# The order of loads, stores and copies around a tiled softmax attention: four moves on SyncE, GpSimd, ScalarE and VectorE

## The chip, the cores and the metric

The kernel runs on one core of a Trainium2 chip. A core has five engines with instruction streams of their own: TensorE (PE in the profile, its weight loads PEld), VectorE (DVE), ScalarE (ACT), GpSimd (POOL) and SyncE (SP), which here does nothing but issue DMAs. Every stream runs in order, and streams wait for one another with semaphores. The metric is the device time of one launch in microseconds.

## The reference, cut to what matters

Two decoder blocks act on x, which is 64 sequences of 64 rows with 256 features. The first block is a channel attention against a context of the same shape and a quantised feed-forward layer; the second is a state-space cross term and a mixture of low-rank experts. The change touches the first attention alone:

```python
qk = jnp.einsum('bhdq,bhdl->bhql', qh, kh) * scale
sm = jax.nn.softmax(qk, axis=-1)
ret = jnp.einsum('bhql,bhdl->bhdq', sm, vh)
x = x + jnp.tanh(g_xattn[0]) * gamma * ret
```

Queries qh are the layer-normalised x, keys kh and values vh are the context. For each sequence, 8 heads of 8 rows each make a 256 x 256 score matrix with an inner dimension of 8.

## The kernel before, in words

The attention is worked off in 32 tiles; a tile holds two sequences, so 16 heads. `HEADS_ALL` is 512 heads in all. Queries and keys are each split into three bf16 parts, written to a scratch in DRAM (`parts_scratch`) and read back into `pack` in a layout in which six products of parts stand along the inner dimension. A pack has five buffers (`SLOTS`), the parts two, the context values `v_in` one (it holds two tiles).

For each head the kernel computes the scores twice. The first product s1 (L468) only serves to find the row maxima: DVE reduces it (L426, two heads at a time). The maxima are split in two by POOL, turned by PE (`turn_maxima`, L481), copied from PSUM to `neg_rows` by ACT (`copy_maxima`, L352), and loaded by SP as two more rows of the tile's pack (`load_maxima`, L171). The second product s2 (L463) then has the maximum already subtracted, and ACT takes its exponential (L377). The s1 product runs 43 heads (`LEAD`) ahead of the s2 product; PE issues one s2 and one s1 head per step, in order. Values times probabilities is L497.

The s2 scores go through three PSUM places in a ring. After the 14th head of a tile (head 13) the turned maxima of the tile after next take one place of this ring, so head 16, three places later, may be written only when ACT has copied those maxima.

Three streams have loops over rounds m, each round written for what surrounds tile m:

- SP, `sync`, L212 to L236: `load_maxima(m+1)`, `load_pack(m+4)` (four DMAs, L165; waits until the parts of that tile have landed in the scratch, and until the buffer's former tile is done), `store_parts(m+5)` (two DMAs, L151 and L152; waits for POOL's parts), and in even rounds, with j = m // 2, `store_inverse` (L192), `load_ratio` (numerators and factors, L199 and L202), `store_pv` (L180, and L184 for the denominators) and `load_values` (L143); in odd rounds `load_rows` (x and context, L139).
- POOL, `gpsimd`, L314 to L334: the split of a context tile and of a query tile into parts (L246 to L252; the query part waits for ACT's `normalize` of that tile), `split_maxima` (L283, L285), `copy_values` (L296, from `v_in` into the blocked layout that PE reads), `rate` (L265 to L270) and, in odd rounds, `add` (L310 and L312: numerator times factor, added to x).
- ACT, `scalar`: 16 exponentials per tile, with `normalize` (L342) behind the second, `copy_maxima` behind the last, and two copies of values from PSUM (L361).

SP issues all DMAs of the attention, but for eight weight loads that ACT issues in tiles 4 to 11. Before the first tile DVE fills five constant blocks of the packs with ones (`ones`, L406, 128 x 2048 bf16 each), takes statistics of the first five tiles, and computes the decay powers (L669 to L683); its first reduction of scores comes after that. `gain0` (L413) is a product that waits for ACT's tanh.

## Time and profile before

| | |
|---|---|
| time, median of 3 runs | 1307.99 us (1302.8 to 1309.16) |
| profiled execution | 1310.58 us, of which its span is 1308.9 us |
| first exponential to last exponential of the attention | 52.5 to 426.1 us |
| busy over the span | PE 91%, DVE 75%, ACT 54%, POOL 47% |
| mean granted TensorE clock | 0.978 |

The span is counted from the first to the last instruction of the execution. Busy shares are over the whole kernel, which has several stages: the attention takes the first third, where PE is busy 70 to 90% of the time, and the expert layers, where PE is busy all the time, take the rest.

### The profile page before, as it was taken

To read this page: it belongs to the slowest core of one execution; us is meant where nothing else is said; L and a number is where in the kernel's file an instruction comes from. 1 tells how busy PE (TensorE), PEld (TensorE's weight loads), DVE (VectorE), ACT (ScalarE), POOL (GpSimd) and SP (SyncE) were. 2 spreads that over 40 slices of the span, in tenths; PEclk is the share of its full clock that TensorE was granted. 3 is DMA by queue.
4 is the path that set the end of the run, shared out by engine and by line. 5 is a ranking of instruction groups with operands and counts; after the bars stand their busy time and mean duration, and the time that the engine had idled before them with its cause. 6 is when DMAs were issued, how large, how long until landed. Compare 5 with 4: busy or idle time off the path is not lost.

```text
span 1308.9 us, 23821 instructions
## 1 busy us (share of the span) xinstructions
PE 1189.1 (91%) x8650; PEld 564.4 (43%) x8724; DVE 982.0 (75%) x1816; ACT 710.8 (54%) x1226; POOL 616.0 (47%) x872
## 2 busy tenths in 40 slices
PE   0787888888889879999999999999999999999999
PEld 0232332333333434464454445446446446446445
DVE  6997797998989677875885785696687687677444
ACT  1387787888888737436425534624633643643220
POOL 6454666666643324623642651651561472353241
PEclk9998897999999969999999999999999999999999
DMA  6667777677663421001100100100100100010000
GB/s 172 179 181 206 192 207 195 206 195 196 177 164 126 141 64 25 25 1 33 33 1 25 41 1 25 42 1 17 30 20 17 25 25 17 17 33 1 18 1 17
DMA packets 103788, 101.05 MB, mean 77 GB/s; under 512 B 41719, under 2 KB 80632, under 8 KB 103416
## 3 DMA queue, kind: packets, MB, share of 16 engines
q1 hardware_dynamic: 102662, 96.89, 26.6%
q10 hardware_dynamic: 1010, 2.63, 0.8%
q8 instruction: 70, 1.15, 0.4%
q14 instruction: 46, 0.38, 0.1%
HBM read 60.70 MB, written 30.41 MB: 70 GB/s over the span
## 4 chain that ended last, share of the span: by engine, by line
PE 48%; DVE 24%; DMA 10%; issue 5%; SPq 5%; ACT 4%; POOL 4%; ACTq 0%; DVEq 0%; POOLq 0%
PE bank L1403 37%; DMA parts_scratch<-second 9%; DVE neg_max L426 6%; DVE sm L1024 4%; DVE st L1029 2%; PE bank L463 2%; PE bank L1494 2%; SPq L165 2%; ACT d L941 2%; POOL sm L768 1%; PE bank L497 1%; PE bank L1539 1%; PE bank L1514 1%; DVE main L1040 1%; DVE main L1047 1%
## 5 line engine op out<-in xcount | busy, mean ns | idle before, releaser
L1403 PE MATMUL bank<-main,area 128*128 128x512 bf16 x1983 | 445.7, 379 | 7.6 <-DVE main L1040 4.0
L426 DVE TENSOR_REDUCE neg_max<-bank 128x4 f32<-128x1024 f32 x256 | 299.5, 1212 | 48.2 <-PE bank L468 47.5
L377 ACT ACTIVATE main<-bank 128x512 f32<-128x512 f32 x512 | 280.7, 604 | 66.0 <-PE bank L463 62.0
L1403 PEld LDWEIGHTS bank<-main,area 128*128 128x128 bf16 x2016 | 196.1, 98 | 248.5 <-DVE main L1040 9.9
L463 PE MATMUL bank<-area 50*128 50x256 bf16 x1024 | 178.2, 282 | 48.6 <-DVE neg_max L426 16.4
L468 PE MATMUL bank<-area 48*128 48x256 bf16 x1024 | 177.6, 293 | 37.7 <-DMA area<-parts_scratch 22.1
L1403 PE MATMUL bank<-second,area 128*128 128x512 bf16 x826 | 198.2, 386 | 7.7 <-ACT main L878 3.4
L878 ACT ACTIVATE main<-bank 128x512 f32<-128x512 f32 x112 | 66.7, 596 | 222.9 <-PE bank L1403 222.9
L779 POOL TENSOR_TENSOR main<-main,second 128x512 f32<-128x512 f32 x56 | 72.7, 1298 | 215.0 <-issue 135.5
L497 PE MATMUL bank<-main,area 128*32 128x256 f32 x2048 | 171.2, 408 | 0.3 <-ACT main L377 0.3
L1040 DVE TENSOR_TENSOR main<-main,bank 128x512 f32<-128x512 f32 x112 | 76.9, 687 | 112.4 <-ACT main L878 111.3
L463 PEld LDWEIGHTS bank<-area 50*128 50x128 bf16 x1024 | 68.2, 96 | 187.9 <-DVE neg_max L426 75.0
L1403 PEld LDWEIGHTS bank<-second,area 128*128 128x128 bf16 x864 | 83.2, 99 | 105.5 <-ACT main L878 8.1
L784 POOL TENSOR_TENSOR main<-main,second 128x512 f32<-128x512 f32 x56 | 89.0, 1589 | 59.6 <-DVE main L1040 59.6
L1403 PE MATMUL bank<-area,main 128*128 128x256 bf16 x864 | 102.8, 273 | 0.0
L1403 PEld LDWEIGHTS bank<-area,main 128*128 128x128 bf16 x864 | 82.3, 98 | 18.1 <-issue 6.7
L468 PEld LDWEIGHTS bank<-area 48*128 48x128 bf16 x1024 | 66.6, 97 | 50.2 <-issue 24.2
L941 ACT ACTIVATE d<-x,sm 128x256 f32<-128x256 f32 x64 | 33.2, 590 | 98.6 <-POOL sm L772 98.6
L790 POOL TENSOR_TENSOR main<-main 128x512 f32<-128x512 f32 x56 | 81.6, 1457 | 4.4
L1047 DVE TENSOR_TENSOR main<-main 128x512 bf16<-128x512 f32 x56 | 68.9, 1230 | 0.4
L497 PEld LDWEIGHTS bank<-main,area 128*32 128x32 f32 x2048 | 41.5, 110 | 58.1 <-issue 50.9
L811 POOL TENSOR_SCALAR hq<-h 128x1024 bf16<-128x1024 f32 x32 | 33.5, 1046 | 66.3 <-DVE h L1137 66.3
(174 smaller groups left out, 1514.0 us busy)
## 6 DMA issues: line engine op xcount, KB each, us to landing
area<-parts_scratch SPq DMA_DIRECT2D x128, 192.0 KB
parts_scratch<-second SPq DMA_DIRECT2D x32, 384.0 KB, 5.1
pv_scratch<-second SPq DMA_DIRECT2D x32, 256.0 KB
parts_scratch<-second SPq DMA_DIRECT2D x32, 128.0 KB, 7.2
area<-in_values_dram SPq DMA_DIRECT2D x16, 256.0 KB, 5.7
area<-pv_scratch SPq DMA_DIRECT2D x16, 256.0 KB
area<-inverse_scratch SPq DMA_DIRECT2D x16, 256.0 KB
h<-summaries SPq DMA_DIRECT2D x32, 128.0 KB
```

What stands on the lines that cost most here:

```text
L377: nc.scalar.activation(probs[:, i % PROBS, :, :].rearrange("p a q -> p (a q)"), s2[:, place_of_head[i] % 3, :], ACT.Exp, scale=SCALE).then ...
L426: nc.vector.tensor_reduce(neg_max[:, T % 2, :, h, :], s1[:, 2 * (n % 2):2 * (n % 2) + 2, :].rearrange("p b (m l) -> p b m l", m=2), AX.X, ...
L463: last = nc.tensor.matmul(s2[:, r % 3, k * D:(k + 1) * D], second[rows2, 1, k * P:(k + 1) * P], second[rows2, 0, :], start=True, stop=True)
L468: last = nc.tensor.matmul(s1[:, 2 * (n % 2) + b1, k * D:(k + 1) * D], first[rows1, 0, k * P:(k + 1) * P], first[rows1, 1, :], start=True, ...
L497: last = nc.tensor.matmul(pv[32 * j:32 * j + 32, u, :], vT[:, T % 2, a, b, h, :], probs[:, (4 * k + 2 * e + b) % PROBS, a, :], start=(g == ...
L779: nc.gpsimd.tensor_tensor(w0[:, f % 2, :], gated[:, o % 2, :], rw_rows[:, 0, :], ALU.mult).then_inc(sem("weighted"), 1)
L784: nc.gpsimd.tensor_tensor(w1[:, f % 2, :], gated[:, o % 2, :], rw_rows[:, 1, :], ALU.mult).then_inc(sem("weighted"), 1)
L790: nc.gpsimd.tensor_tensor(wc[:, f % 2, :], w0[:, f % 2, :], w1[:, f % 2, :], ALU.add).then_inc(sem("mixed"), 1)
L878: nc.scalar.activation(sil[:, o % 2, :], X[:, 2 * (f % 2), :], ACT.Silu).then_inc(sem("silu"), 1)
L1040: nc.vector.tensor_tensor(gated[:, o % 2, :], sil[:, o % 2, :], X[:, 2 * (f % 2) + 1, :], ALU.mult).then_inc(sem("gated"), 1)
L1047: nc.vector.tensor_tensor(gc_lo[:, f, :], wc[:, f % 2, :], gc_hi[:, f, :], ALU.subtract).then_inc(sem("gc_lo"), 1)
L1403: last = mm(out, lhs[a], rhs[b], start=start and i == k == 0, stop=stop and 3 * i + k == n - 1, skip_group_check=True)
```

## The change: what it does

There are five edits, all in the attention.

1. SP's round: `store_parts(m+5)` stands directly behind `load_pack(m+4)`; before it stood behind `store_inverse`, `load_ratio` and `store_pv`.
2. SP's round: `load_ratio` is issued in odd rounds (in the last four rounds still in even ones). POOL's `add`, which uses it, moves by one round, to the even ones.
3. `load_values` is issued by POOL (`dma_start` on GpSimd), in even rounds directly behind `copy_values`; SP issues it no longer.
4. ACT's `copy_maxima` is issued behind the exponential of head 14 of a tile, no longer behind that of head 15.
5. DVE's last three `ones` stand before the product that waits for tanh, no longer behind it and behind the statistics.

```diff
@@ sync @@
-            def load_values(j):
-                at_least(sp, sem("v_copied"), 2 * j)
-                sp.dma_start(v_in, t["values_dram"][j]).then_inc(sem("v_in"), 16)
...
                 if 0 <= m + 1 < TILES:
                     load_maxima(m + 1)
+                if 0 <= m + 4 < TILES:
+                    load_pack(m + 4)
+                if 0 <= m + 5 < TILES:
+                    store_parts(m + 5)
                 if m % 2 == 0 and 0 <= j - 2:
                     store_inverse(j - 2)
-                if 0 <= m + 4 < TILES:
-                    load_pack(m + 4)
-                if m % 2 == 0 and 0 <= j - 2:
+                if 0 <= j - 2 and (m % 2 == 1 and m < TILES - 4 or m % 2 == 0 and m >= TILES - 4):
                     load_ratio(j - 2)
...
                 if m % 2 == 0 and 0 <= j - 1 < TILES // 2:
                     store_pv(j - 1)
-                if 0 <= m + 5 < TILES:
-                    store_parts(m + 5)
-                if m % 2 == 0 and 0 <= j + 1 < TILES // 2:
-                    load_values(j + 1)
@@ gpsimd @@
+            def load_values(j):
+                at_least(pool, sem("v_copied"), 2 * j)
+                pool.dma_start(v_in, t["values_dram"][j]).then_inc(sem("v_in"), 16)
...
                 if 0 <= m + 1 < TILES:
                     copy_values(m + 1)
+                if m % 2 == 0 and 0 <= m + 2 < TILES:
+                    load_values(m // 2 + 1)
                 if m + 6 < TILES:
                     rate(m + 6)
-                if m % 2 == 1 and 0 <= back:
-                    add(back)
+                if m % 2 == 0 and 0 <= back - 1 or m == TILES - 3:
+                    add(back - (m % 2 == 0))
@@ scalar @@
-                if at == 15 and m + 2 < TILES:
+                if at == 14 and m + 2 < TILES:
                     copy_maxima(m + 2)
@@ vector @@
             for T in range(2):
                 statistics(T)
+            ones(2)
+            ones(3)
+            ones(4)
             dve.wait_ge(sem("tanh"), 1)
             nc.vector.tensor_tensor(t["gain0"][:, :], t["tanh"][:, 0:1], t["g"][:, 4:5], ALU.mult).then_inc(sem("gain0"), 1)
-            ones(2)
             for T in range(2, 5):
                 statistics(T)
-            ones(3)
-            ones(4)
```

SP's queue of DMAs, in the middle of the attention. The first block is of the kernel before: an even round from its inverse on, then the start of the odd round. `parts_scratch<-second` is the store of parts, `area<-parts_scratch` the load of a pack, `area<-neg_rows` the maxima, `area<-pv_scratch` and `area<-inverse_scratch` the ratio.

```order
L192 DMA inverse_scratch<-inverse 128x64
L165 DMA area<-parts_scratch 24x2x2048 x4
L199 DMA area<-pv_scratch 128x1x512
L202 DMA area<-inverse_scratch 128x1x512
L180 DMA pv_scratch<-second 8x16x512 x2
L184 DMA den<-second 128x1x64
L151 DMA parts_scratch<-second 128x6x256
L152 DMA parts_scratch<-second 128x2x256
L143 DMA area<-in_values_dram 128x512
L171 DMA area<-neg_rows 2x16x128 x2
L165 DMA area<-parts_scratch 24x2x2048 x4
L151 DMA parts_scratch<-second 128x6x256
```

The same queue in the changed kernel, from the pack of an even round to the rows of the odd round behind it (its lines are numbered anew: L161 is the pack, L147 and L148 the parts, L188 the inverse, L176 and L180 the values' products and denominators, L195 and L198 the ratio).

```order
L161 DMA area<-parts_scratch 24x2x2048 x4
L147 DMA parts_scratch<-second 128x6x256
L148 DMA parts_scratch<-second 128x2x256
L188 DMA inverse_scratch<-inverse 128x64
L176 DMA pv_scratch<-second 8x16x512 x2
L180 DMA den<-second 128x1x64
L167 DMA area<-neg_rows 2x16x128 x2
L161 DMA area<-parts_scratch 24x2x2048 x4
L147 DMA parts_scratch<-second 128x6x256
L148 DMA parts_scratch<-second 128x2x256
L195 DMA area<-pv_scratch 128x1x512
L198 DMA area<-inverse_scratch 128x1x512
```

In the even round five DMAs (two of the ratio, two of the products, one of the denominators) stood between pack and parts, and now none does; the ratio stands in the odd round; the values are gone from this queue.

POOL's rows of the changed kernel in the second half of an even round (in the kernel before the DMA row is not there; there L310 and L312 are the two instructions of `add`, at the end of odd rounds):

```order
L277 CAST neg_parts<-neg_max 128x2x16
L279 TENSOR_TENSOR neg_parts<-neg_max,neg_parts 128x2x16
L290 COPY area<-area 128x8x2x8 x2
L310 DMA area<-in_values_dram 128x512
L259 TENSOR_SCALAR rstd<-mean_var 128x1
L262 TENSOR_TENSOR rstd<-rstd,half_neg 128x1
L264 TENSOR_SCALAR rstd<-mean_var,rstd 128x1
```

The load of the next two tiles' values now stands between the copies of the present ones (L290) and the rate of a later tile (L259 to L264).

ACT's rows around the copy of the maxima, one piece of the difference; L377 are exponentials of one head each, L352 is the copy, L342 the normalisation behind the second exponential of the next tile:

```order
-L377 ACTIVATE main<-bank 128x512 x3
-L352 COPY neg_rows<-bank 64x128
-L377 ACTIVATE main<-bank 128x512 x2
-L342 ACTIVATE z<-x,rstd 128x256
+L377 ACTIVATE main<-bank 128x512 x2
+L352 COPY neg_rows<-bank 64x128
+L377 ACTIVATE main<-bank 128x512 x3
+L342 ACTIVATE z<-x,rstd 128x256
```

One exponential has moved from ahead of the copy to behind it, in each tile.

## Rows read from the trace of the kernel before

**Rows 1.** The page: granted TensorE clock in 40 slices of the span

```profile
PEclk9998897999999969999999999999999999999999
```

**Rows 2.** Stretches: start:end, us, busy us (instructions), PEclk, DMA share, GB/s

```profile
core 0: us, PE busy (x) PEld busy (x) DVE busy (x) ACT busy (x) POOL busy (x), PEclk, DMA share, GB/s
...
109.00:139.00 30.00, 23.49 (x294) 8.57 (x294) 22.16 (x23) 21.57 (x45) 15.53 (x35) 0.89 0.84 224
...
197.00:236.00 39.00, 34.62 (x391) 11.55 (x387) 30.16 (x32) 29.63 (x61) 24.34 (x54) 0.82 0.73 198
304.66:326.55 21.89, 19.38 (x262) 7.13 (x258) 19.86 (x21) 19.45 (x41) 15.13 (x33) 1.00 0.70 191
```

**Rows 3.** Timeline of PE: turned maxima, one per tile, third and last

```profile
63.53 0.24 PE L481 MATMUL bank<-identb,neg_parts 128*64 128x128 bf16 x1
...
401.24 0.24 PE L481 MATMUL bank<-identb,neg_parts 128*64 128x128 bf16 x1
```

**Rows 4.** Timeline around copies of maxima, two tiles apart (last row)

```profile
325.74 0.25 ACT L352 COPY neg_rows<-bank 64x128 bf16<-64x128 bf16 x1
...
326.13 0.27 PE L463 MATMUL bank<-area 50*128 50x256 bf16 x1 [0.34 <-ACT neg_rows L352]
...
326.58 2.36 DVE L426 TENSOR_REDUCE neg_max<-bank 128x4 f32<-128x1024 f32 x2 [0.71 <-PE bank L468]
...
347.63 0.25 ACT L352 COPY neg_rows<-bank 64x128 bf16<-64x128 bf16 x1
```

**Rows 5.** Waits of PE and PEld, 60 to 440 us: total, times, longest

```profile
PE bank L463 <- ACT neg_rows L352: 9.9, 28, 0.7
...
PEld bank L463 <- DMA area<-parts_scratch: 10.4, 7, 2.4
...
PEld bank L463 <- DMA area<-neg_rows: 4.4, 1, 4.4
```

**Rows 6.** Timeline of SP's DMA issues: start us, us

```profile
105.58 7.68 SPq L152 DMA_DIRECT2D parts_scratch<-second  x1
...
309.52 1.55 SPq L165 DMA_DIRECT2D area<-parts_scratch  x4
311.17 0.38 SPq L151 DMA_DIRECT2D parts_scratch<-second  x1
...
318.49 1.93 SPq L165 DMA_DIRECT2D area<-parts_scratch  x4
...
324.00 0.49 SPq L151 DMA_DIRECT2D parts_scratch<-second  x1
...
332.78 1.56 SPq L165 DMA_DIRECT2D area<-parts_scratch  x4
```

**Rows 7.** SP's own waits, 60 to 426 us: total, times, longest

```profile
SPq L165 <- DMA parts_scratch<-second: 51.7, 22, 3.4
```

**Rows 8.** Waits of POOL, 60 to 426 us: total, times, longest

```profile
POOL area L296 <- DMA area<-in_values_dram: 33.1, 9, 9.4
```

**Rows 9.** Line L143, the values' load: ns min/median/max; landing

```profile
L143 SPq DMA_DIRECT2D area<-in_values_dram x16: 467/594/3192, 37.5 to 389.8; - x16
...
DMA to landing us min/median/max: 4.2/5.7/10.2
```

**Rows 10.** Timeline of POOL: two instructions of a split

```profile
350.12 0.40 POOL L246 CAST second<-z 128x256 bf16<-128x256 f32 x1 [2.14 <-issue]
350.60 0.67 POOL L248 TENSOR_TENSOR rest<-z,second 128x256 f32<-128x256 f32 x1
```

**Rows 11.** Timelines of DVE and PE before the first tile

```profile
14.21 0.34 DVE L413 TENSOR_TENSOR gain<-tanh,g 128x1 f32<-128x1 f32 x1 [7.76 <-ACT tanh L366]
...
20.10 1.76 DVE L406 MEMSET area<- 128x2048 bf16 x1 [0.37 <-issue]
...
22.09 1.04 PE L468 MATMUL bank<-area 48*128 48x256 bf16 x8 [22.09 <-DMA area<-parts_scratch]
...
23.98 0.17 DVE L669 MEMSET ones<- 128x128 f32 x1
...
27.72 1.21 DVE L426 TENSOR_REDUCE neg_max<-bank 128x4 f32<-128x1024 f32 x1
```

## The prediction

> **What bounds the kernel now.** I read the page's clock row first: TensorE runs at full clock but for some slices in the first third, which is the attention [rows 1]. The change lies there alone, so I went to the stretches and the timelines of that third.
>
> Its pace first. PE turns maxima once per tile; the third such row is at 63.53 us and the last at 401.24, so 29 tiles take 337.7 us, 11.64 each [rows 3]. In a quiet part two tiles take 347.63 - 325.74 = 21.89 us, 10.94 each [rows 4]. The difference, 0.70 us x 29 = 20.3 us, is lost to something that comes and goes.
>
> What comes and goes are DMA waits. PE's weight loads waited 10.4 us in 7 pieces for packs and once 4.4 us for maxima [rows 5], and behind such waits the clock is at its lower level for a while: 197 to 236 us has a mean of 0.82, 109 to 139 us of 0.89, the quiet stretch 1.00 [rows 2]. The reader should see that three engines are nearly full in the quiet stretch (PE 19.4, DVE 19.9, ACT 19.5 of 21.9 us) and POOL is not (15.1).
>
> Why packs come late shows in SP's issues. From one pack of an even tile to the next of the same kind (309.52 to 332.78) are 23.26 us, more than the 21.89 that the engines need: SP's chain is the slower loop, and the engines run into it as often as their lead is used up. The chain is: pack, store of parts, landing of the parts, next pack. In the odd round the store goes out 1.65 us behind the pack (311.17) and the next pack follows at 318.49. In the even round the store waits in the queue until 324.00, 5.5 us behind its pack, and lands only at 332.78, since five DMAs are ahead of it [rows 6]. SP spent 51.7 us in 22 waits for such landings [rows 7]. Once, at 105.58, issuing a store took 7.68 us [rows 6], and the maxima behind it were the 4.4 us above.
>
> **Edits 1 and 2, parts behind the pack, ratio in odd rounds.** The even round's store goes out 1.65 us behind its pack, as the odd one's does. With the odd round's 7.3 us to the next pack (311.17 to 318.49), a round of the chain is 1.65 + 7.3 = 9.0 us, under the 10.9 of the engines; the chain falls off the path. What it can give is the 20.3 us; what it must give is bounded by nothing from below, since a landing can stay late (0). Against the whole: ACT's weight loads share the DMA engines in tiles 4 to 11 (share 0.84 in 109 to 139 us [rows 2]), and some of the 20.3 belongs to work that the change leaves alone. I take 15. SP now waits for POOL's parts ahead of inverse, products, ratio and rows. These are used one or two tiles later, so a wait of a few us there is hidden by a tile's 10.9 us; without that cover `add` and the products' buffers would be late next. `add` moves together with its ratio by one round and costs the same.
>
> **Edit 3, values by POOL.** SP loses one issue per two tiles, 0.47 to 3.19 us, median 0.59 [rows 9]. POOL no longer waits up to 9.4 us for values, 33.1 us in all [rows 8]: the load now goes out as soon as `v_in` is free. That wait is not on PE's path by itself, so I book nothing for it. Issuing costs POOL time in its own stream, 16 times. The trace has no DMA from POOL; the nearest rows are the same load on SP, 0.47 to 3.19 us [rows 9], and the dearest issue of any kind is 7.68 [rows 6]. Below nothing it can't be: an instruction is added. I take 1 us, near SP's median with something on top. It is hidden by POOL's 6.8 idle us per two tiles (21.89 - 15.13 [rows 2]); behind it stand `rate`, for which ACT's normalisation waits, and `add`. Cost on the path: 0.
>
> SP's loads of values landed in 4.2 to 10.2 us, median 5.7 [rows 9], in line behind packs and stores. The Trainium skill, "DMA: Bandwidth & Descriptors", section "Issuing engine by pattern", gives plain loads to Sync and calls that path generally faster than GpSimd's; its section on the anatomy of a GpSimd DMA fits 2.0 us + bytes / 436e3, by which 256 KB would land in an estimated 2.6 us. By the first a move to GpSimd loses, by the second it is faster than this kernel's median; either way the sum stays as it is, for the path has no term for it. The rule speaks for rival E.
>
> **Edit 4, maxima behind head 14.** In each tile PE stands before head 16 until ACT's copy is through: 0.34 us at 326.13, and DVE, whose next scores come from the same PE step, idles 0.71 [rows 4]. It is 9.9 us in 28 tiles [rows 5]. The copy is 0.25 us and moves ahead of one exponential; it then ends about half a microsecond earlier, before PE has finished the values in between, so the wait should go. Head 15's exponential comes 0.25 us later; its place in the ring is wanted two steps after. Upper bound 9.9; lower bound 0, since DVE and ACT are each about 10% short of full and can put a wait of their own in its place. I take 0.3 us x 29 = 8.7.
>
> **Edit 5, constants first.** DVE idles 7.76 us before the product at 14.21 that waits for tanh; three memsets of 1.76 us fit in. The two behind the statistics then no longer stand between 20.10 and 23.98, so the first reduction moves from 27.72 to about 23.8, 3.9 us earlier; its first scores are ready from 22.09 + 1.04 us on [rows 11]. From there the run to the first exponential is one reduction after another, if packs 1 to 3 come in time. Upper bound 3.9, lower 0 (a pack is late instead). I take 3.
>
> **The sum.** 15 + 8.7 + 3 = 26.7 us. The profiled execution took 1310.58 us, so 1283.9; it stands 2.6 us above the median of 1307.99, so on that scale **1281**.
>
> **Rivals.**
> - B: a wait takes the place of the removed ones. Edit 4's is replaced by DVE's, and edit 5 meets a late pack: 15 us alone, 1293. For it: all three engines are at 89 to 91% of the quiet stretch [rows 2]. Against: the wait at 326.13 names ACT's copy and nothing else.
> - C: the reorder doesn't do what it says, because the DMA engines' load, not SP's order, makes landings late. The bytes stay the same, in less time. Then 8.7 + 3 = 11.7 us, 1296. For it: share 0.84 and 224 GB/s where the first waits lie. Against: the quiet stretch has 0.70 [rows 2], and the store of the odd round lands in time with the same bytes about.
> - D: the gains cancel against new waits of SP for POOL's parts: within 0.5% of 1308.
> - E, slower: GpSimd becomes the bound through the price of its DMA. POOL is busy 15.13 us in 33 instructions per two tiles [rows 2]; between two of a split are 0.08 us (350.12 + 0.40 to 350.60 [rows 10]), so one pair of tiles can't take it less than 15.13 + 33 x 0.06, about 17.1 us (0.06 is my estimate of the mean gap). From 23.28 - 17.1 = 6.2 us per load on, POOL's loop is slower than before's 2 x 11.64. At 7.68, the dearest issue on record, a pair takes 24.8 us: 14.5 pairs x 1.5 = 22 us more, less 3 of edit 5: 1327. Against: it is ten times SP's median for the same load.
> - The Trainium skill speaks for E too, in "DMA: Bandwidth & Descriptors", "SWDGE vs HWDGE vs iDMA": descriptors of such a DMA are written by GpSimd's own cores. No run here shows what that takes.
> - F: with POOL's waits for values gone and the chain off the path, all of 20.3 + 9.9 + 3.9 = 34.1 us and a little more come: 1272 or less.
>
> **Chances.** Forecast (gain of 20 to 31 us) 0.54; B 0.16; C 0.08; D 0.08; E 0.08; F 0.06. About 0.5%, 6.5 us, is what a measurement of this kernel tells from no change: before's three runs lie 6.4 us apart. Faster by more: 0.54 + 0.16 + 0.08 + 0.06 = 0.84; within: 0.08; slower: 0.08. For the range I take in the forecast, B, C and most of F: up to C's 1296 with half of D's width on top, 1302; down to F's 1272 less 6 for a tile pace that I don't foresee, 1266. All that is left out is E, most of D and a piece of F.
>
> **What the changed profile would show.** Right: the turned maxima 10.5 to 10.8 us apart on average; PE's waits for packs and maxima loads all but gone, and with them the clock digits under 9 before slice 14; the store of parts 1.7 us behind its pack in even rounds; PE's row "L463 <- ACT neg_rows" gone and DVE's idle time before head 16 about 0.35; the first reduction near 23.8 us and the first exponential near 49; POOL's wait for values gone. Wrong: a pace still at 11.6 with SP waiting for landings (C); POOL without idle time and its DMA many us long (E); first exponential still near 52 with PE waiting for a pack (B).

## The result, and the profile after

The changed kernel takes 1300.82 us (median of 7 runs, 1293.9 to 1305.43), the kernel before beside it 1308.64 (1302.8 to 1311.14). The ratio is 0.9941, 95% interval 0.9915 to 0.9967: a gain of 7.8 us, where 26.7 were forecast. The profiled execution (1305.43 us) has a span of 1303.7 us, 5.2 under that of before; it lies 4.6 us above the median, so the rows below may show more waiting than most executions have.

The clock row of the page, for [rows 1]:

```profile
PEclk9999888999998969999999999999999999999999
```

Stretches of the changed kernel, for [rows 2]:

```profile
core 0: us, PE busy (x) PEld busy (x) DVE busy (x) ACT busy (x) POOL busy (x), PEclk, DMA share, GB/s
105.00:140.00 35.00, 24.65 (x298) 8.69 (x294) 22.66 (x25) 22.30 (x47) 18.60 (x42) 0.80 0.79 191
140.00:235.00 95.00, 83.92 (x1036) 29.24 (x1033) 80.39 (x85) 77.73 (x161) 61.31 (x132) 0.91 0.80 197
235.00:320.00 85.00, 73.57 (x980) 26.81 (x979) 79.78 (x83) 73.48 (x153) 58.74 (x130) 1.00 0.81 196
```

The clock still falls in the attention: its mean is below 1 in both stretches up to 235 us, and the digit is 8 once more at the attention's end (slice 13, 391 to 424 us). The start and the pace come from timelines: DVE's first reduction and ACT's first exponential, then PE's third and last turned maxima, for [rows 3, 11]:

```profile
23.01 1.21 DVE L426 TENSOR_REDUCE neg_max<-bank 128x4 f32<-128x1024 f32 x1
...
49.55 0.60 ACT L377 ACTIVATE main<-bank 128x512 f32<-128x512 f32 x1 [1.05 <-PE bank L463]
...
59.66 0.24 PE L481 MATMUL bank<-identb,neg_parts 128*64 128x128 bf16 x1
...
393.68 0.24 PE L481 MATMUL bank<-identb,neg_parts 128*64 128x128 bf16 x1
```

The first reduction is 4.7 us earlier, the first exponential 3.0 (49.55 against the 52.5 of the table before). The 29 tiles in between take 334.0 us, 11.52 each, against 11.64: a gain of 3.7 us over all of them. Yet where no wait disturbs, the pace has improved by much more. ACT's first exponentials of two tiles that lie two apart:

```profile
334.47 1.08 ACT L377 ACTIVATE main<-bank 128x512 f32<-128x512 f32 x2 [0.30 <-PE bank L463]
...
355.56 0.60 ACT L377 ACTIVATE main<-bank 128x512 f32<-128x512 f32 x1 [0.30 <-PE bank L463]
```

That is 21.09 us for two tiles against 21.89 [rows 4], 0.40 per tile; over 29 tiles 11.6 us. So about 8 us were given back, and the waits of PE and its weight loads, 60 to 440 us, show where most of it went, for [rows 5]:

```profile
PEld bank L463 <- DVE neg_max L426: 72.9, 129, 1.9
...
PEld bank L463 <- DMA area<-neg_rows: 15.5, 5, 9.1
...
PEld bank L463 <- DMA area<-parts_scratch: 6.0, 6, 1.9
```

The row that names ACT's copy (9.9 us in 28) is gone. Waits for DMAs have grown from 14.8 to 21.5 us, and most are now for the maxima's two loads of 8 KB; the longest, 9.1 us, lies in the stretch of ACT's weight loads. SP's issues show why, for [rows 6]:

```profile
162.12 1.55 SPq L161 DMA_DIRECT2D area<-parts_scratch  x4
163.77 0.58 SPq L147 DMA_DIRECT2D parts_scratch<-second  x1
...
165.38 0.67 SPq L195 DMA_DIRECT2D area<-pv_scratch  x1
166.09 0.68 SPq L198 DMA_DIRECT2D area<-inverse_scratch  x1
166.81 0.54 SPq L139 DMA_DIRECT2D x<-in_x_dram  x1
167.39 0.43 SPq L139 DMA_DIRECT2D main<-in_ctx_dram  x1
167.87 2.43 SPq L167 DMA_DIRECT2D area<-neg_rows  x2
172.69 1.57 SPq L161 DMA_DIRECT2D area<-parts_scratch  x4
174.37 0.39 SPq L147 DMA_DIRECT2D parts_scratch<-second  x1
...
187.90 1.56 SPq L161 DMA_DIRECT2D area<-parts_scratch  x4
```

The even round begins with the pack at 172.69. Its store does go out 1.68 us behind it, as foretold. But the next pack, which waits for the landing, follows only at 187.90, 13.5 us later. Ahead of that store stand the four loads of 256 KB of the odd round: the ratio, which the change put there, and the rows, which always stood there. From pack to pack over two tiles are 25.8 us here. The landing of the store's second DMA, its last line the time from issue to landing:

```profile
L148 SPq DMA_DIRECT2D parts_scratch<-second x1: 1620/1620/1620, 174.8 to 174.8; - x1
...
DMA to landing us min/median/max: 13.1/13.1/13.1
```

SP's own waits, 60 to 426 us, for [rows 7]; L161 is the pack, L147 the store of parts:

```profile
SPq L147 <- POOL second L246: 23.6, 16, 2.2
SPq L161 <- DMA parts_scratch<-second: 20.1, 19, 2.5
```

Its waits for landings have fallen from 51.7 to 20.1 us, but it now waits 23.6 us for POOL's parts; in the kernel before these were 1.4 us.

### The profile page after: what moved, and what is told of

Same layout as the page of the kernel before. It is cut to its first block, busy times and chain, and to the rows that moved or that the text cites. A ratio compares the mean times of both kernels' runs of the same rounds, so it can differ in the third digit from the quotient of the medians.

```text
span 1303.7 us, 23821 instructions
## 1 busy us (share of the span) xinstructions
PE 1190.1 (91%) x8650; PEld 563.2 (43%) x8724; DVE 981.0 (75%) x1816; ACT 709.0 (54%) x1226; POOL 627.6 (48%) x888
## 4 chain that ended last, share of the span: by engine, by line
PE 50%; DVE 25%; DMA 8%; issue 5%; ACT 4%; POOL 4%; SPq 2%; ACTq 0%; POOLq 0%; DVEq 0%
PE bank L1403 37%; DVE neg_max L426 8%; DMA parts_scratch<-second 5%; DVE sm L1024 4%; PE bank L463 3%; PE bank L497 3%; DVE st L1029 2%; DMA area<-neg_rows 2%; PE bank L1494 2%; ACT d L941 2%; DMA area<-parts_scratch 2%; POOL sm L768 1%; PE bank L1539 1%; PE bank L1514 1%; DVE main L1040 1%
## 5 line engine op out<-in xcount | busy, mean ns | idle before, releaser
L377 ACT ACTIVATE main<-bank 128x512 f32<-128x512 f32 x512 | 280.7, 604 | 63.4 <-PE bank L463 59.6
L463 PE MATMUL bank<-area 50*128 50x256 bf16 x1024 | 179.5, 285 | 44.1 <-DVE neg_max L426 21.5
```

The source lines that it names most:

```text
L377: nc.scalar.activation(probs[:, i % PROBS, :, :].rearrange("p a q -> p (a q)"), s2[:, place_of_head[i] % 3, :], ACT.Exp, scale=SCALE).then ...
L463: last = nc.tensor.matmul(s2[:, r % 3, k * D:(k + 1) * D], second[rows2, 1, k * P:(k + 1) * P], second[rows2, 0, :], start=True, stop=True)
```

## The experiments

Ratios are to the kernel before, run on the same chip. For every kernel I also worked out, from the issue and landing records, three means over tiles 8 to 27 (ten in even rounds, ten in odd; the stretch where most waits lie): how long after its pack the store of parts is issued ("lag"), how long from that issue to the landing of the later of its two DMAs, and from pack to pack over two tiles. Wait sums are those of PE's weight loads, 60 to 426 us. The pace is between the third and the last turned maxima, per tile. All columns but the ratio come from one profiled execution of each kernel, which can lie off its median: by +5.7 us in e45, +4.6 in the changed kernel, +3.7 in maxpool, -4.3 in sevenbefore, -5.9 in maxrows, and by 3.3 or less in the others.

| kernel | ratio, 95% interval | pace, us | waits for packs + maxima, us | lag, even | landing even, odd | two packs, us |
|---|---|---|---|---|---|---|
| before | 1 | 11.64 | 10.4 + 4.4 | 5.49 | 9.35, 7.11 | 24.43 |
| changed | 0.9941 (0.9915 to 0.9967) | 11.52 | 6.0 + 15.5 | 2.77 | 11.14, 7.86 | 24.33 |
| e45 | 0.9952 (0.9928 to 0.9976) | 11.71 | 24.3 + 0 | 5.44 | 9.75, 6.93 | 24.44 |
| e123 | 0.9995 (0.9979 to 1.0011) | 11.60 | 6.7 + 14.0 | 2.11 | 11.43, 7.86 | 24.30 |
| thin | 0.9857 (0.9834 to 0.988) | 11.00 | 0.4 + 6.1 | 3.43 | 5.95, 5.98 | 22.59 |
| maxpool | 0.9881 (0.9859 to 0.9903) | 11.13 | 5.8 + 0 | 3.49 | 9.63, 6.62 | 23.30 |
| rowspool | 0.9847 (0.9817 to 0.9877) | 11.05 | 8.1 + 1.5 | 2.12 | 8.22, 9.04 | 22.95 |
| maxrows | 0.9909 (0.9879 to 0.994) | 10.96 | 6.9 + 0 | 3.76 | 7.79, 7.16 | 22.79 |
| valsp | 0.9969 (0.9946 to 0.9992) | 11.50 | 9.3 + 15.2 | 2.10 | 9.77, 9.31 | 24.17 |
| maxquarters | 0.9933 (0.9911 to 0.9956) | 11.15 | 9.6 + 0 | 3.35 | 9.71, 7.15 | 23.43 |
| ratioeven | 1.0095 (1.0067 to 1.0123) | 12.11 | 2.5 + 0 | 2.07 | 6.82, 7.83 | 25.19 |
| rowseven | 0.9857 (0.9833 to 0.9881) | 11.19 | 7.6 + 6.0 | 2.09 | 8.25, 9.20 | 22.89 |
| rows45 | 1.0089 (1.0059 to 1.012) | 12.11 | 29.1 + 5.0 | 5.26 | 9.50, 8.72 | 25.83 |
| pvact | 1.0047 (1.0021 to 1.0073) | 12.00 | 4.3 + 0 | 2.75 | 10.67, 7.41 | 24.51 |
| seven123 | 0.9961 (0.994 to 0.9981) | 11.47 | 1.8 + 7.3 | 2.65 | 6.64, 7.87 | 23.61 |
| sevenbefore | 1.0019 (0.9998 to 1.004) | 11.52 | 7.1 + 7.7 | 5.29 | 9.26, 7.37 | 24.09 |
| sevenmax | 0.9874 (0.9849 to 0.99) | 10.94 | 9.2 + 0 | 2.85 | 7.62, 8.13 | 22.25 |

**The two halves: e45 and e123.** e45 is the kernel before with edits 4 and 5, e123 the changed kernel without them:

```diff
-                if at == 15 and m + 2 < TILES:
+                if at == 14 and m + 2 < TILES:
                     copy_maxima(m + 2)
```

(and `ones(2)` to `ones(4)` ahead of `gain0`; e123 has both the other way round.)

> The kernel before with edits 4 and 5 alone (maxima behind head 14, constants first); SP's queue as it was. Theory A (the backlog in the DMA engines sets when parts land, whatever their place in SP's queue): the engines get faster by 0.35 us a tile but run into the same landings, so only the 3 us of the start and a little more are kept: ratio 0.994 to 0.998, and the waits of PE for packs grow from 10 to 15 us or more. By the terms of the prediction (8.7 + 3 = 11.7 us, independent of the chain): ratio 0.991.

> The changed kernel with edits 4 and 5 undone: SP's order, ratio in odd rounds and values by GpSimd alone. Theory A: the store of parts is issued earlier but lands as late, since ratio and rows now stand in front of the next pack and its store: ratio 0.997 to 1.003, pace of the turned maxima at 11.4 to 11.7 us. By the prediction's term of 15 us: ratio 0.9885, pace 11.1.

Theory A was right in both. e45 gains 6.3 us (by its interval 3.1 to 9.4), where the prediction's terms gave 11.7; e123 gains nothing that can be measured, 0.7 us and 2.7 at most, where 15 were foretold. The waits of PE's weight loads in e45:

```profile
PEld bank L463 <- DMA area<-parts_scratch: 24.3, 11, 4.9
```

The faster tile runs into the old chain of pack and store more often: 24.3 us for packs against 10.4 [rows 5].

**thin: fewer bytes in SP's queue.**

```diff
-                    sp.dma_start(pv_dram[u, :, w], pv_sb[:, u, w, :, :]...
+                    sp.dma_start(pv_dram[u, 0:1, w], pv_sb[0:16, u, w, :, :]...
...
-                sp.dma_start(num, t["num_dram"][u]).then_inc(sem("num_in"), 16)
+                sp.dma_start(num[0:16, :], t["num_dram"][u][0:1]).then_inc(sem("num_in"), 16)
...
-                sp.dma_start(factor, src).then_inc(sem("factor_in"), 16)
+                sp.dma_start(factor[0:16, :], src[0:1]).then_inc(sem("factor_in"), 16)
```

> The changed kernel, with the products' store and the ratio's two loads cut to 16 of their 128 rows in the pairs of tiles 2 to 13 (this leaves out part of the attention's result; waits, order and count of the DMAs stay): about 0.9 of 4.4 MB per two tiles less. Theory A (bytes ahead in the ring): the store of parts lands 3 to 4 us earlier in both rounds, waits for packs and maxima nearly vanish but for the stretch of ACT's weight loads, pace of the turned maxima 10.7 to 10.9, ratio to before 0.980 to 0.986. Theory B (place in the queue, number of issues): little changes, 0.991 to 0.996.

(The cut lines hold for these pairs alone; the other pairs keep the full transfers.) The order of issues is that of the changed kernel; only the bytes are fewer. Even and odd landings fall to 6.0 us, the pace to 11.0, and the ratio to 0.9857, inside A's range (the pace is a little above its range). So the landing is not a fixed delay. But thin takes its bytes from the DMA engines as a whole as well as from SP's queue, and does not tell the two apart; rowspool and rowseven, which leave the bytes as they are, do.

**maxpool: the maxima past SP's queue.**

```diff
@@ sync @@
-                if 0 <= m + 1 < TILES:
-                    load_maxima(m + 1)
@@ gpsimd @@
+                if 0 <= m + 1 < TILES:
+                    load_maxima(m + 1)
```

> The changed kernel, with the maxima's two small loads per tile issued by GpSimd at the start of its round instead of by SP, so that they stand behind nothing in SP's queue and ring. Theory B (the small loads are held up by what stands ahead of them in SP's queue and ring; the rest is in time): PE's waits for maxima loads, 15.5 us, and the half clock behind them go: ratio to before 0.980 to 0.986. Theory A: they go too, but waits for packs take most of their place: 0.990 to 0.996. If GpSimd's two more issues per tile (0.63 us each) are too much for it: over 1.000.

The waits for maxima are gone, and 0.6% with them; the result lies between the two theories' ranges. The price shows on POOL, which now waits for ACT's copy in its own order:

```profile
POOL area L303 <- ACT neg_rows L353: 29.5, 19, 5.1
```

Its parts come later, and the lag of the store rises to 3.5 us.

**rowspool and maxrows: the rows past SP's queue.**

```diff
@@ sync @@
-                if 4 <= m + 9 < TILES and (m + 9) % 2 == 0:
+                if m < 1 and (m + 9) % 2 == 0:
                     load_rows((m + 9) // 2 + 1)
@@ gpsimd @@
+                if m >= 1 and m + 9 < TILES and (m + 9) % 2 == 0:
+                    load_rows((m + 9) // 2 + 1)
```

> The changed kernel, with one part moved: the loads of rows of x and ctx for tiles 10 and later (512 KB per two tiles) are issued by GpSimd behind its copies of the values, not by SP. The bytes are the same, and every other issue on SP keeps its order. Theory A (SP's own queue is the limit: what stands ahead in it decides when the maxima's 8 KB loads and the even round's store of parts land): with 512 KB of some 2.3 MB per two tiles gone from the queue, the TensorE weight loads' waits for the maxima's loads fall from 15.5 us in 5 to 8 or less, the even round's store of parts lands 9 us or less behind its issue (10 to 13 in the changed kernel), and the ratio to before is 0.983 to 0.990. Theory B (the sixteen DMA engines' total load is the limit, whichever queue carries it): waits for the maxima and the packs stay at 17 us or more together, ratio 0.992 to 0.997.

> The changed kernel with both the maxima's two loads of 8 KB per tile (as in maxpool) and the rows' loads for tiles 10 and later issued by GpSimd. Theory A (SP's queue is the limit): pack waits no more than 3 us between 60 and 390 us, pace 10.7 to 11.0 us per tile, ratio 0.980 to 0.986, as in thin, though no byte is left out. Theory B (total load of the DMA engines): pack waits of 4 us or more remain, the pace stays at 11.1 or more, ratio 0.987 to 0.991. A third outcome: the rows now stand ahead of the maxima in GpSimd's queue, so that waits for the maxima come back (5 us or more); ratio 0.990 to 0.995.

rowspool has the lowest ratio of all, though its interval overlaps those of thin, rowseven and sevenmax: 1289.14 us (1286.41 to 1290.21), 1.5% under the kernel before and 0.9% under the changed one, with every byte still moved. The even round's store lands in 8.2 us instead of 11.1, and the maxima's waits go from 15.5 to 1.5 us:

```profile
PEld bank L473 <- DMA area<-parts_scratch: 8.1, 7, 2.9
...
PEld bank L473 <- DMA area<-neg_rows: 1.5, 1, 1.5
```

Theory A's numbers hold for it. maxrows adds maxpool's edit and does not add its gain: its pace of 10.96 is in A's range, its pack waits of 6.9 us in B's, its ratio of 0.9909 at the upper edge of B's, and the third outcome's waits for maxima did not come. Its profiled execution took 1290.0 us and the others 1294.8 to 1298.4, so the profile can't show where the rest of the time went; this stays open.

**valsp: edit 3 undone.**

```diff
@@ gpsimd @@
-                if m % 2 == 0 and 0 <= m + 2 < TILES:
-                    load_values(m // 2 + 1)
@@ sync @@
                     store_pv(j - 1)
+                if m % 2 == 0 and 0 <= j + 1 < TILES // 2:
+                    load_values(j + 1)
```

> The changed kernel with the loads of the values back on SP (at the end of the even round, behind the store of PV's sums), all else as changed. Theory A (SP's queue is the limit): 256 KB per two tiles more in that queue, and a wait of SP for the copies of the values; the waits for maxima and packs grow from 21.5 us to 25 or more, ratio 0.996 to 1.002. Rival (GpSimd's issues, 0.6 us each and through software descriptors, cost as much as they give): ratio 0.990 to 0.994, that of the changed kernel or better.

0.9969 and its waits of 24.5 us are about as A said, but its interval overlaps that of the changed kernel. The difference, 0.0028, is 3.7 us, and the two half-widths (0.0026 and 0.0023, put together as 0.0035) make it uncertain by 4.5: no cost of edit 3 is seen, and a gain isn't shown.

**maxquarters: ACT's weight loads in small pieces.**

```diff
-                if at == 9 and 4 <= m < 4 + len(early):
-                    dst, src = early[m - 4]
+                if at in (5, 9) and 4 <= m < (12 if at == 9 else len(early) - 4):
+                    dst, src = early[m - 4 + (8 if at == 5 else 0)]
```

> maxpool, with the two 1 MB loads of w1 and w2 that ScalarE issues in rounds 4 and 5 cut into quarters of 32 partitions, one quarter a round from round 4 to 11, and the six small loads beside them. Theory A1 (the stall near 123 us is the DMA engines' burst of 2 MB beside SP's queue): the 3.67 us wait at 123.57 us of maxpool goes below 1.5 us and no wait of 3 us takes its place; ratio 0.983 to 0.987 (maxpool 0.9881). Rival (that stall is the tiles' own phase in SP's queue and not ScalarE's loads): a wait of 3 us or more stays between 100 and 140 us, ratio 0.987 to 0.990.

The rival's sign is there: a wait of 3 us or more between 100 and 140 us (maxpool's was 3.67 at 123.57):

```profile
132.97 0.10 PEld L464 LDWEIGHTS bank<-area 50*128 50x128 bf16 x1 [3.99 <-DMA area<-parts_scratch]
```

So cutting the burst does not end that stall, and what causes it stays open. The ratio, 0.9933, is above both ranges and worse than maxpool's.

**ratioeven: edit 2 undone.**

```diff
-                if 0 <= j - 2 and (m % 2 == 1 and m < TILES - 4 or m % 2 == 0 and m >= TILES - 4):
+                if m % 2 == 0 and 0 <= j - 2:
                     load_ratio(j - 2)
```

(and `add` back to odd rounds.)

> The changed kernel with the second edit undone: the ratio's two loads (512 KB) and GpSimd's use of them stay in the even rounds, between the inverse's store and the store of PV's sums, as before the change; the parts' stores still go out behind the packs. The prediction's reading (the second edit only takes a wait out of the odd round, and the store behind its pack is what gains): ratio 0.990 to 0.995. Theory A (what counts is the bytes and waits that stand ahead of the next urgent issue in SP's queue): the even round now holds 1.06 MB and a wait for the inverse's landing ahead of the odd round's maxima and pack, the odd round 512 KB; the waits for packs and maxima stay at 20 us or more in all, and the ratio is 0.995 to 1.003.

Slower than before, and beyond both ranges. The waits for packs and maxima, 2.5 us, are not A's 20 either; the time goes to a wait of DVE that neither named. SP's issues in an even round:

```profile
226.78 0.39 SPq L147 DMA_DIRECT2D parts_scratch<-second  x1
227.21 0.55 SPq L148 DMA_DIRECT2D parts_scratch<-second  x1
227.86 0.67 SPq L188 DMA_DIRECT2D inverse_scratch<-inverse  x1
228.63 1.11 SPq L195 DMA_DIRECT2D area<-pv_scratch  x1
234.21 0.62 SPq L198 DMA_DIRECT2D area<-inverse_scratch  x1
...
236.27 1.07 SPq L180 DMA_DIRECT2D den<-second  x1
```

The inverse is stored behind the parts now, so SP stands from 229.74 to 234.21 for its landing. Behind it stands the load of denominators, for which DVE waits in the middle of its reductions:

```profile
DVE inverse L403 <- DMA den<-second: 27.7, 9, 5.5
```

Without edit 2 the changed kernel is 1.5% slower (1.0095 against 0.9941), although the even round's store lands in 6.8 us. In the changed kernel a whole round lies between the inverse's store and the load that needs it.

**rowseven: the rows in the even rounds, same queue.**

```diff
-                if 4 <= m + 9 < TILES and (m + 9) % 2 == 0:
-                    load_rows((m + 9) // 2 + 1)
+                if m == -5:
+                    load_rows(3)
+                if m % 2 == 0 and m + 10 < TILES:
+                    load_rows(m // 2 + 6)
```

> The changed kernel with the rows' loads at the end of the even rounds, behind the store of PV's sums, a round earlier than in the changed kernel; same queue, same bytes. Theory A: the long landing changes sides. The odd round's 1 MB ahead of the even round's pack and store becomes 512 KB, the even round's 0.58 MB becomes 1.1 MB; the even round's store of parts lands 9.5 us or less behind its issue (10 to 13 in the changed kernel), the odd round's store 9 us or more; waits of 12 to 25 us in all stay, now in front of the odd tiles; ratio 0.990 to 0.998. Rival (only the even round's chain is tight, the odd round has slack for it): waits under 10 us, ratio 0.983 to 0.989.

Bytes and queue are those of the changed kernel; the odd round holds 512 KB less and the even one 512 KB more. The time falls from 0.9941 to 0.9857. Landings are as A said (8.25 and 9.20), but the ratio is the rival's, while the waits of 13.6 us are A's. An even round and the odd one behind it:

```profile
218.50 1.56 SPq L161 DMA_DIRECT2D area<-parts_scratch  x4
220.15 0.38 SPq L147 DMA_DIRECT2D parts_scratch<-second  x1
...
228.26 1.66 SPq L161 DMA_DIRECT2D area<-parts_scratch  x4
230.03 0.39 SPq L147 DMA_DIRECT2D parts_scratch<-second  x1
...
239.01 1.55 SPq L161 DMA_DIRECT2D area<-parts_scratch  x4
```

Pack to pack is 9.76 and 10.75 us here, both under the engines' 10.94 [rows 4], as the prediction had drawn it. On average over tiles 8 to 27 two packs take 22.89 us, though, 11.4 each.

**rows45: the relief without edits 1 to 3.** e45 with rowspool's edit.

> Before, with edits 4 and 5 alone (maxima behind head 14, constants first), and the rows' loads for tiles 10 and later issued by GpSimd behind its copies; order of SP's other issues as before, values on SP, the ratio in even rounds, the parts' stores last. Theory A (bytes in SP's queue decide; the order of parts and ratio decides little): the 24.3 us of pack waits of e45 fall below 12 us, ratio 0.984 to 0.990. Rival (the order of edits 1 and 2 pays once the queue is relieved): pack waits stay above 15 us, ratio 0.991 to 0.996, so that edits 1 to 3 are worth 0.5% or more on top of it (rowspool 0.9847).

Neither: it is slower than before and than e45. The store still goes out 5.3 us behind its pack, and its landing does not shrink (9.50 us), while the odd round's grows from 6.93 to 8.72. The waits:

```profile
PEld bank L473 <- DMA area<-parts_scratch: 29.1, 11, 4.3
...
POOL area L299 <- DMA area<-in_values_dram: 48.9, 12, 9.8
```

So a load that leaves SP's queue is not gone: its bytes now move beside the store, which may be what lengthens the odd landing. POOL waits for values (43.8 us in e45), and rows and parts behind them are later. What of this makes it 1.4% slower than e45 is not separated. With edits 1 to 3 (rowspool) the same relief gives 2.4% more.

**pvact: the products' stores issued by ACT,** on top of rowspool.

```diff
                 nc.scalar.copy(pv_sb[:, j % 2, u, T % 2, :], pv[:, u, :]).then_inc(sem("pv_sb"), 1)
+                if U % 4 == 3 and j < TILES // 2 - 1:
+                    act.wait_ge(sem("pv_sb"), 4 * j + 4)
+                    if j >= 2:
+                        act.wait_ge(sem("num_in"), 16 * (j - 1))
+                    for w in range(2):
+                        act.dma_start(pv_dram[j % 2, :, w], ...).then_inc(sem(f"pv_out{j % 2}"), 16)
```

> rowspool with the two stores of PV's sums (512 KB per two tiles) of pairs 0 to 14 issued by ScalarE right behind its copy of the second one, no longer by SP. Theory A (SP's queue is the limit still): pack waits fall from rowspool's 8.8 us to 4 us or less, pace from 11.05 to 10.8 us per tile or less, ratio 0.978 to 0.983. Theory B (beyond rowspool the limit is the DMA engines' load or the vector engine's work): no change, 0.983 to 0.987. Rival: ScalarE's issues and its wait for its own copy cost its exponentials 1 us per pair; ratio 0.987 to 0.992.

Worse than each of the three. ACT now stops between exponentials, in front of its new stores, once for 7.63 us. The row names no releaser (`issue`); the rows of the ratio's numerators (`num_in`), whose landing stands in the code there, name ACT as waiting for them for 14.7 us in 3:

```profile
ACT main L394 <- issue: 17.8, 5, 7.6
```

The even store's landing is back at 10.67 us. In the round at 220 us ACT issues its 512 KB at 221.38 and 221.99, and SP the store at 221.78; that this is the cause is likely but not separated from ACT's stops.

**seven123, sevenbefore, sevenmax: which part pays where.** rowseven's edit on e123, on the kernel before, and on maxpool.

> rowseven without edits 4 and 5: edits 1 to 3 alone, with the rows' loads at the end of the even rounds. If the prediction's 15 us of edits 1 and 2 failed only because the odd round came to hold 1 MB (ratio and rows) ahead of the next pack and store: ratio 0.985 to 0.991, waits for packs and maxima under 10 us, against 0.9995 of e123, where the rows stay in the odd rounds. Rival (edits 1 to 3 are worth nothing in either place, and rowseven's gain is that of edits 4 and 5 set free): ratio 0.995 to 1.001.

> The kernel before with one thing changed: the rows' loads at the end of the even rounds instead of the odd ones. Theory (the chain of pack, store, landing, next pack sets the pace; here the even round's store still goes out 5.5 us behind its pack, and the odd round's pack and store now stand behind 512 KB more): two tiles take 24 us or more between packs, ratio 0.992 to 1.004. Rival (where the rows stand is all that counts, edits 1 and 2 add nothing): ratio 0.984 to 0.990, as rowseven.

> rowseven with the maxima's two small loads per tile issued by GpSimd, as in maxpool. Theory (the maxima's 6.0 us of waits go and the packs' waits stay or shrink): ratio 0.979 to 0.984. Rival (as maxrows over rowspool: GpSimd then waits for ScalarE's copies in its own order, its parts come later, and SP's stores with them): ratio 0.985 to 0.991.

Place of the rows alone (sevenbefore) gives nothing, as its theory said. Edits 1 to 3 with the rows out of the way give 0.9961, 5.1 us (2.5 to 7.9): inside the rival's range, though its interval leaves out no change, and far less than 15. sevenmax keeps rowseven's time: the maxima's waits go, POOL waits 25.6 us for ACT's copies, and the rival's range is met.

## Why the prediction was wrong, step by step

**Bound before: right in kind, too large in size.** e45 shows it best: give the engines a shorter tile and leave the chain, and pack waits go from 10.4 to 24.3 us while two packs still take 24.44. But the chain did not own all of the 20.3 us. In seven123 lag and landing of both rounds add up to 20.0 us per two tiles (2.65 + 6.64 even, 2.86 + 7.87 odd), under the engines' 21.9, and its waits for packs and maxima are 9.1 us; yet its pace is 11.47, just 0.17 under before. From 230 to 277 us, for one, two tiles take 23.3 us there without any DMA wait of PE. What holds the rest is open.

**Edits 1 and 2: the step that failed.** "With the odd round's 7.3 us to the next pack (...), a round of the chain is 1.65 + 7.3 = 9.0 us". The 1.65 came (1.68 at 174.37; 2.77 on average with waits for POOL's parts, against 5.49). The 7.3 was read from the odd round's store, which had 256 KB of values and a pack queued since the store before it. I carried it over to the even round's, which had the rows' 512 KB ahead of it and got the ratio's 512 KB from the same edit. Its landing took 11.14 us on average. Lag and landing, even and odd (the odd lag worked out in the same way), show the bill: before 5.49 + 9.35 + 2.08 + 7.11 = 24.0 us, changed 2.77 + 11.14 + 2.33 + 7.86 = 24.1. Of the 2.7 us that the even lag lost, 1.8 came back as its longer landing and 1.0 in the odd round. So two packs take 24.33 us instead of 24.43, and the term of 15 us, edit 3 with it, measures 0.7 us (e123).

That what stands ahead at the time is the cause, and not the edits' order as such, is shown twice: fewer bytes (thin) and 512 KB moved into the other round (rowseven) each bring the landing down and the time to 0.9857. The table says the same of the kernels with edit 1: where the odd round keeps both ratio and rows (changed, e123, maxpool, valsp, maxquarters), the even store lands in 9.6 to 11.4 us; where it keeps one of them, or the ratio is thinned, in 6.0 to 8.3, but for pvact. Another queue's bytes seem to count too, if they start beside the store: rows45's odd landing grew from 6.93 to 8.72, and pvact's even one from rowspool's 8.22 to 10.67. A short landing alone is not enough: ratioeven has 6.8 us and is slower than the changed kernel, by its wait for denominators.

The Trainium skill, "DMA: Bandwidth & Descriptors", section "Queues, rings and completion order", says that each DMA engine works off one queue's descriptors in order and takes turns between queues. The landings of one queue, 5.95 to 11.43 us with the bytes ahead, agree with the first; the turns no run shows by themselves. It is a rule that I should have weighed.

Even with half of these bytes moved on, edits 1 to 3 alone are worth 5.1 us (seven123), so 15 was also too large for what was left to win at the old tile time.

The same step stood in the argument against rival C, that the odd round's store lands in time "with the same bytes about": it did not have them ahead of it.

The ratios of edits 1 to 3 against edits 4 and 5 (with intervals in the table above):

| rows in | none | 4, 5 | 1 to 3 | all |
|---|---|---|---|---|
| odd rounds | 1 | 0.9952 | 0.9995 | 0.9941 |
| even rounds | 1.0019 | not run | 0.9961 | 0.9857 |

**Edit 3: right in the sum.** POOL's issue takes 0.63 us (median of 16, with a longest of 0.79), not 1; POOL's waits for values are gone; rival E fell. The trace of the changed kernel shows a median landing of 6.9 us for these loads, against 5.7 from SP before [rows 9], with another order of issues around them; valsp, where the issuer alone differs, has 7.9 from SP:

```profile
L143 SPq DMA_DIRECT2D area<-in_values_dram x16: 458/1624/2408, 34.9 to 384.5; - x16
...
DMA to landing us min/median/max: 4.8/7.9/9.4
```

The Trainium skill, "DMA: Bandwidth & Descriptors", calls Sync's path generally faster ("Issuing engine by pattern"); these traces don't bear that out for this load, where SP's queue was the fuller one, and the time did not hang on it. The estimate of 2.6 us from its anatomy of a GpSimd DMA is far under the measured 6.9.

**Edit 4: mechanism right, term not kept.** The wait for ACT's copy is gone and a quiet tile is 0.40 us shorter, more than the 0.3 I took. This is of edits 4 and 5: two quiet tiles take 21.09 us in e45 too, and 21.88 in e123. With the landings late it came back as DMA waits: edits 4 and 5 measure 6.3 us on the kernel before (e45) and 7.1 on e123 (0.9995 to 0.9941). With the rows in even rounds they measure 13.6 us (0.9961 to 0.9857), near the 11.7 that I had for both.

**Edit 5: right, in part by luck.** The first exponential is 3.0 us earlier; 3 was the term. The first reduction came 4.7 us earlier, more than the 3.9 that I had as upper bound, and waits for packs took part of that: PE's weight loads stood 1.43 us at 31.50 and 2.95 at 42.62 for them.

**Rivals.** C came nearest in kind, 1296 against 1300.8, with 0.08 of the chance. It had the wrong half, though: not the engines' load whatever SP's order, since rowseven gains 11 us on the changed kernel by order alone. D's sign came too: SP waits 23.6 us for POOL's parts, and the mean lag is 2.77 us, not 1.68. It is not what sets the time, since thin and maxpool have lags of 3.4 and 3.5 us and are faster; what it costs beside the landings is not separated. Nothing in my rivals had the change itself lengthen a landing. Of the signs I had set for "wrong", the pace near 11.6 was there; SP's waits for landings were fewer, 20.1 us. That 1300.8 lies within the range of 1266 to 1302 is luck: the upper end was there for C's 1296, and the mechanism of the forecast did not come.

**The end.** Of the 7.6 us by which the last turned maxima are earlier, 5.2 are left in the span. They are not lost in PE's last wait, for DVE, which is longer in the changed kernel (second row) but ends 7.3 us earlier:

```profile
422.05 0.81 PE L1494 MATMUL bank<-area,xqT 128*128 128x512 bf16 x3 [1.23 <-DVE xqT L1248]
...
414.72 1.49 PE L1494 MATMUL bank<-area,xqT 128*128 128x512 bf16 x3 [3.18 <-DVE xqT L1248]
```

They are lost behind it. The next 37 matmuls, the same in both, end after 3.7 us in the kernel before (first row) and after 5.9 in the changed one (second row, into which a few more fall), where the granted clock is at its lower level, 1.2 GHz, after the 3.18 us without work:

```profile
core 0: us, PE busy (x) PEld busy (x) DVE busy (x) ACT busy (x) POOL busy (x), PEclk, DMA share, GB/s
422.05:425.80 3.75, 3.63 (x37) 1.29 (x36) 3.40 (x14) 2.59 (x6) 1.31 (x2) 1.00 0.12 46
...
414.72:420.60 5.88, 5.88 (x41) 1.99 (x44) 3.86 (x14) 3.66 (x7) 2.58 (x3) 0.50 0.07 25
```

## What to carry to other kernels

When a DMA is moved out of the way of one urgent transfer, write down what stands ahead of the next urgent one in the same queue, in bytes, before and after: a landing read from one place of a queue does not hold at another. Judge a reorder together with what it shares its round with; here edits 1 to 3 measured 0.7 us with 1 MB in the odd round and 5.1 with half of it in the even one, and all five 7.8 and 18.7. And a faster tile alone gives less than its own gain while a chain of transfers beside it keeps its length: 6.3 us here, where its terms were 11.7.

## What the runs showed of the hardware

A load of 8 KB took some 15 us in a busy queue: the maxima issued at 117.16 us in the changed kernel were what PE waited for until 133.21, 9.09 us of it idle, behind loads of 256 KB and beside ACT's weight loads:

```profile
133.21 0.10 PEld L463 LDWEIGHTS bank<-area 50*128 50x128 bf16 x1 [9.09 <-DMA area<-neg_rows]
```

Issuing stretches too: SP's issue of the inverse's store took 6.17 us at 125.90, and of one store of products 4.48 at 178.91. The granted clock was 0.80 between 105 and 140 us and 1.00 between 235 and 320. It was mostly at its lower level behind that wait (0.54 from 133.20 to 140.00 us), and at the attention's end the same work took 2.1 us longer for it, so such a wait costs more than its own length. GpSimd's issue of the values took 0.59 to 0.79 us of its stream, and moving the rows' loads there gave a time that can't be told from that of moving them by one round on SP (0.9847 and 0.9857). ScalarE was a bad place for a store whose buffer has to be waited for (1.0047 against rowspool's 0.9847), since its exponentials stand behind that wait.
